# GpSimd adds the squared norms for six of eight column banks, two more tiles of the last sweep run inside the search, and the weights come one block earlier

### What does this kernel compute?

```python
z = _lap_mul(A, x) @ W1 + b1            # 4096 x 128
z = leaky_relu(z, 0.1)
sq = sum(z * z, -1)
d2 = maximum(sq[:, None] + sq[None, :] - 2.0 * (z @ z.T), 0.0)
S = exp(-sqrt(d2 + 1e-10) / 2.0)
S = where(ranks < 4, S, 0.0)            # ranks of each row, largest S first
A2 = S + A
d = 1 / sqrt(sum(A2, -1))
out = (d[:, None] * (A2 @ (d[:, None] * x))) @ W2 + b2
```

### Which lines change?

GpSimd adds the squared norms for three of the four chunks (columns 0 to 3071) instead of two; TensorE leaves the fourth product out for these. The widened norms of the third chunk are made behind block 5 with two products and one more copy and lie in the buffer of a kept tile (half 0, tile 14), which the last sweep therefore loads from HBM like the others. 17 instead of 15 tiles are early (new ones behind blocks 23 and 27), so 47 are late. The weights of a group are made one block earlier: ScalarE's part after the copies of a group's second following block instead of the third, its root after those of the third instead of the fourth, with GpSimd's sums moved likewise.

```diff
--- before.py
+++ after.py
@@ -24,9 +24,9 @@
 BODY = 8
 PEELED = 16
 LOOPS = (NK - PEELED) // BODY
-EARLY = 15
+EARLY = 17
 DISTS = 3
-SPREAD_AT, ADD_FROM, ADDED = 4, 6, 2
+SPREAD_AT, ADD_FROM, ADDED = 4, 6, 3
 NEAR = 8
 AHEAD_HI = 4
 RAW, HI, LO = 4, 4, 2
@@ -166,20 +166,22 @@
     return next(g for g, (first, n) in enumerate(SETTLED) if first <= t < first + n)
 
 
-RINGED = [[t for t in range(NK) if t not in KEPT[h]] for h in range(2)]
+LENT = (0, KEPT[0][2])
+STILL = [[t for t in KEPT[h] if (h, t) != LENT] for h in range(2)]
+RINGED = [[t for t in range(NK) if t not in STILL[h]] for h in range(2)]
 EARLY_TILES = RINGED[0][:EARLY]
-AFTER = dict(zip((9, 10, 11, 12, 13, 14, 15, 17, 18, 19, 21, 22, 24, 25, 26), EARLY_TILES))
+AFTER = dict(zip((9, 10, 11, 12, 13, 14, 15, 17, 18, 19, 21, 22, 23, 24, 25, 26, 27), EARLY_TILES))
 assert len(AFTER) == EARLY and all(settled_in(t) <= (k - 9) // GROUP for k, t in AFTER.items())
 RUNWAY = RINGED[0][EARLY:EARLY + 4]
-LATE = ([(0, t) for t in KEPT[0]] + [(1, t) for t in KEPT[1]] + [(0, t) for t in RUNWAY]
+LATE = ([(0, t) for t in STILL[0]] + [(1, t) for t in STILL[1]] + [(0, t) for t in RUNWAY]
         + [(0, t) for t in RINGED[0][EARLY + 4:]] + [(1, t) for t in RINGED[1]])
 LAST_IN = [(LAST + h, [t for h_, t in LATE if h_ == h][-1]) for h in range(2)]
 FIRST = {0: EARLY_TILES[0], 1: KEPT[1][0]}
-LOADED = [(0, t) for t in EARLY_TILES] + [(h, t) for h, t in LATE if t not in KEPT[h]]
-
-
-
-NEAR_IN = {14: (0, 0), 20: (0, 1), 26: (0, 2), 32: (0, 3), 38: (1, 0), 44: (1, 1), 48: (1, 2)}
+LOADED = [(0, t) for t in EARLY_TILES] + [(h, t) for h, t in LATE if t not in STILL[h]]
+
+
+
+NEAR_IN = {13: (0, 0), 19: (0, 1), 25: (0, 2), 31: (0, 3), 37: (1, 0), 43: (1, 1), 46: (1, 2)}
 FOLD_IN = 35
 COPY_AFTER, FOLD_AFTER = 18, 20
 
@@ -293,6 +295,7 @@
         bias = {"last": sb("bias_last", [P, P])}
         bias.update({n: before_search(P) for n in ("swish", "embed", "ball")})
         ball_bias = bias["ball"]
+        sq_more = kept_tiles[LENT][:, 0:2 * BANK]
         bb = sb("bb", [P, 8])
         stats = before_search(6 * NK).rearrange("p (k s) -> p k s", s=6)
         SMALL = 35
@@ -827,6 +830,9 @@
                 if k == SPREAD_AT:
                     act.wait_ge(sq_spread, 1)
                     nc.scalar.activation(sq_wide[:], acc(0), ACT.Copy, scale=2.0).then_inc(sq_kept, 1)
+                if k == SPREAD_AT + 1:
+                    act.wait_ge(sq_spread, 2)
+                    nc.scalar.activation(sq_more, acc(0)[:, 0:2 * BANK], ACT.Copy, scale=2.0).then_inc(sq_kept, 1)
 
             def fold_out(e, pieces):
 
@@ -890,9 +896,9 @@
             for k in range(NK):
                 leave(k)
                 g = k // GROUP - 1
+                if g >= 0 and k % GROUP == 1:
+                    weigh(g)
                 if g >= 0 and k % GROUP == 2:
-                    weigh(g)
-                if g >= 0 and k % GROUP == 3:
                     root(g)
             for g in range(NG - 1, NSG):
                 weigh(g)
@@ -1324,20 +1330,22 @@
             def add_squares(k):
 
                 if k == ADD_FROM:
-                    pool.wait_ge(sq_kept, 1)
+                    pool.wait_ge(sq_kept, 2)
                 for c in range(ADDED):
                     cols = slice(2 * BANK * c, 2 * BANK * (c + 1))
                     pool.wait_ge(zz_out, 4 * k + c + 1)
-                    nc.gpsimd.tensor_tensor(dist[k % DISTS][:, cols], dist[k % DISTS][:, cols], sq_wide[:, cols], ALU.add
+                    nc.gpsimd.tensor_tensor(dist[k % DISTS][:, cols], dist[k % DISTS][:, cols],
+                                            sq_wide[:, cols] if c < 2 else sq_more, ALU.add
                                             ).then_inc(sq_added, 1)
 
             pool.wait_ge(neg_done, 1)
             for h in range(2):
                 add_bias(h)
-            for k in range(ADD_FROM, NK):
-                add_squares(k)
+            for k in range(ADD_FROM - 1, NK):
+                if k >= ADD_FROM:
+                    add_squares(k)
                 g = k // GROUP - 1
-                if k % GROUP == 2:
+                if k % GROUP == 1 and g >= 0:
                     total(g)
                 if k % GROUP == 0 and g >= 1:
                     settle(g - 1)
@@ -1418,11 +1426,13 @@
                 if k > 0:
                     ins.then_inc(zz_done, 1)
 
-            def spread_squares():
+            def spread_squares(banks):
 
                 pe.wait_ge(zz_out, 4 * SPREAD_AT - 2)
-                for b in range(4):
-                    ins = nc.tensor.matmul(ps[:, b, :], two_rows[:], sq_row[:, b * BANK:(b + 1) * BANK], start=True, stop=True)
+                if banks[0] > 0:
+                    pe.wait_ge(sq_kept, 1)
+                for b in banks:
+                    ins = nc.tensor.matmul(ps[:, b % 4, :], two_rows[:], sq_row[:, b * BANK:(b + 1) * BANK], start=True, stop=True)
                 ins.then_inc(sq_spread, 1)
 
             def first_squares(c):
@@ -1545,10 +1555,12 @@
                     if k > 0:
                         distances(k, c)
                 if k == SPREAD_AT:
-                    spread_squares()
+                    spread_squares(range(4))
+                if k == SPREAD_AT + 1:
+                    spread_squares((4, 5))
                 if k in AFTER:
                     if AFTER[k] == FIRST[0]:
-                        pe.wait_ge(sq_kept, 1)
+                        pe.wait_ge(sq_kept, 2)
                     whole(LAST, AFTER[k])
             for n, (h, t) in enumerate(LATE):
                 if h == 1 and t == FIRST[1]:
```

### What did one profiled run look like?

The page is one execution under the profiler, slowest core; times in us unless marked ns, Lnnn a source line. Parts: engine busy times, 40 slices in busy tenths (PEclk is TensorE's granted clock), DMA queues, the critical chain, the costliest instruction groups (busy, mean ns, idle before and its releaser), DMA issues.

```text
span 1683.0 us, 19258 instructions
## 1 busy us (share of the span) xinstructions
PE 1603.7 (95%) x6570; PEld 1181.5 (70%) x6570; DVE 1344.7 (80%) x1151; ACT 1130.8 (67%) x1311; POOL 297.4 (18%) x262
## 2 busy tenths in 40 slices
PE   3699898999999999999999999999998999999998
PEld 3377676778878777877778687777786666654454
DVE  6788889878888888888888888888789999991122
ACT  7878877777867878877767667766565556552232
POOL 4000000000000000000000000000016555667775
PEclk9799999999999999999999999999999999999999
DMA  5499896989889898989889796988400332129996
GB/s 192 176 356 362 303 382 220 356 320 353 325 328 367 294 373 299 378 329 376 329 317 374 279 378 249 372 314 319 190 1 26 107 106 82 38 98 366 344 322 236
DMA packets 76332, 460.00 MB, mean 273 GB/s; under 512 B 9376, under 2 KB 19040, under 8 KB 22112
## 3 DMA queue, kind: packets, MB, share of 16 engines
q1 hardware_dynamic: 72160, 450.62, 72.4%
q0 software_dynamic: 4096, 8.40, 1.5%
HBM read 454.75 MB, written 4.19 MB: 273 GB/s over the span
## 4 chain that ended last, share of the span: by engine, by line
PE 75%; DVE 12%; ACT 6%; DMA 4%; issue 3%; ACTq 0%; SPq 0%; DVEq 0%
PE ps L1514 50%; PE ps L1442 13%; DVE lo L979 5%; DMA raw<-adj_t 3%; PE ps L1413 3%; PE ps L1415 2%; PE ps L1414 2%; PE ps L1375 2%; ACT hi L731 2%; DVE sm L1207 2%; DVE sm L1202 2%; PE ps L1417 1%; ACT operand L649 1%; DVE sq_wide L935 1%; ACT operand L758 1%
## 5 line engine op out<-in xcount | busy, mean ns | idle before, releaser
L979 DVE TENSOR_TENSOR lo<-raw,hi 128x2048 fp32r<-128x2048 f32 x345 | 789.0, 2290 | 145.8 <-PE ps L1514 106.8
L1514 PE MATMUL ps<-hi,split_x 128*128 128x512 f32 x2896 | 720.5, 391 | 0.0
L1514 PEld LDWEIGHTS ps<-hi,split_x 128*128 128x128 f32 x2896 | 545.1, 188 | 118.6
L731 ACT CAST hi<-raw 128x2048 fp32r<-128x2048 f32 x230 | 437.8, 1913 | 160.1 <-DMA raw<-adj_t 143.2
L1514 PE MATMUL ps<-lo,split_x 128*128 128x512 f32 x1448 | 407.2, 403 | 23.0 <-DVE lo L979 21.7
L1514 PEld LDWEIGHTS ps<-lo,split_x 128*128 128x128 f32 x1448 | 259.3, 188 | 113.6 <-issue 49.6
L728 ACT ACTIVATE hi<-raw 128x2048 fp32r<-128x2048 f32 x123 | 235.6, 1917 | 68.1 <-DMA raw<-adj 34.6
L1322 POOL TENSOR_TENSOR res<-res,bias_last 128x2048 f32<-128x2048 f32 x2 | 9.2, 4614 | 1178.5 <-DVE neg_sq L1250 1178.5
L1442 PE MATMUL ps<-raw,operand 128*128 128x512 f32 x472 | 206.3, 592 | 0.0
L1442 PEld LDWEIGHTS ps<-raw,operand 128*128 128x128 f32 x472 | 89.1, 190 | 103.7 <-issue 102.4
L1358 POOL DMA_INDIRECT operand<-rows,sm x128 | 122.0, 953 | 41.2 <-issue 37.2
(11 more groups left out here) (215 smaller groups left out, 1420.1 us busy)
## 6 DMA issues: line engine op xcount, KB each, us to landing
raw<-adj_t SPq DMA_DIRECT2D x354, 1024.0 KB, 5.4
raw<-adj SPq DMA_DIRECT2D x64, 1024.0 KB, 5.1
kept<-adj_t SPq DMA_DIRECT2D x5, 1024.0 KB, 9.7
operand<-rows,sm POOLq DMA_INDIRECT x128, 4.8
rows<-operand SPq DMA_DIRECT2D x7, 256.0 KB, 5.7
out<-res SPq DMA_DIRECT2D x7, 256.0 KB, 8.0
rows<-operand SPq DMA_DIRECT2D x1, 192.0 KB, 2.1
out<-res SPq DMA_DIRECT2D x1, 192.0 KB, 2.1
```

The source lines that it names most:

```text
L731: nc.scalar.copy(hi[:, n % HI, :], tile).then_inc(hi_ready, 1)
L979: nc.vector.tensor_tensor(lo[:, n % LO, :], loaded(s, t), hi[:, n_hi % HI, :].bitcast(F32), ALU.subtract).then_inc(lo_ready, 1)
L1514: ins = nc.tensor.matmul(ps[:, 4 * half + b, :], w, tile[:, b * BANK:(b + 1) * BANK], start=(t == 0 and j == 0), stop=True, skip_group_che ...
```

### What were the times without the change?

| | |
|---|---|
| median of three runs | 1683.69 (1680.12 to 1685.29) |
| profiled execution, its own time | 1684.8 |
| its span in the profile | 1683.0 |
| busy: PE, DVE, ACT, POOL | 95%, 80%, 67%, 18% |
| 1340 to 1380, in the search: PE, DVE, ACT, POOL busy | 40.00, 39.86, 23.49, 25.45 of 40 |
| 1460 to 1500, end of the search | 37.83, 35.26, 29.79, 29.74 of 40 |
| 1580 to 1620, late tiles | 40.00, 5.80, 12.15, 30.25 of 40; DMA 0.96, 341 GB/s |
| indirect gather, issue to landing | 4.8 median |

### What was expected?

The gathers were to set the end: 5.4 from VectorE's waits and 2.3 from TensorE made -7.7 at most, less 1 to 1.5 for latency and loads, giving 1677.2, range 1673.5 to 1681.5.

### What happened to the run time?

The kernel needs nearly the same time, 0.24% less.

The changed kernel takes 1680.13 (median of 20 runs, 1676.68 to 1687.43) against 1684.49 (20 runs) for the kernel before: ratio 0.9976, 95% interval 0.9965 to 0.9988, so some 4.0 faster (the medians lie 4.4 apart). Its profiled execution took 1678.63, with a span of 1676.8.

The account below looks back on a forecast made before the run.

Parts of the forecast that it names:

- VectorE's waits would vanish: In the search: earlier weights put the root ahead of the inversion, VectorE loses 5.4 of waits, gathers start about 5 earlier.
- GpSimd's load of 8.0 a block: In the search: three additions, 7.1 a block, about 8.0 with sums and scaling, still under VectorE's 8.86.
- 1 to 1.5 off for the third addition's latency and the loads that replace the lent tile: Before the last MAX8 and in the tile loads: 1 to 1.5 taken off the gain of at most 7.7.
- an overrun of GpSimd, 9.7 in one block: Last groups: GpSimd overruns 8.86, delays MAX8 by 2 to 3 in several, 1688 in all; slower given 0.05.
- The additions themselves: On GpSimd in the search: 2.38 per addition, three a block.
- TensorE's stream would end some 10 earlier and come off the path: TensorE: search ends 3 to 4 earlier, two fewer late tiles save 6.9, so the gathers set the end.
- The gathers' slack of 2.3: End of the kernel before: gathers' results summed at 1676.3 instead of 1678.6, so 2.3 was held for TensorE.

### Why was the prediction right, and where it was not?

**The outcome.** I forecast 1677.2, 6.5 faster, in a range of 1673.5 to 1681.5; measured were 1680.13, ratio 0.9976 (0.9965 to 0.9988), 4.0 faster. The direction and the range held; the gain is some 60% of what I forecast. That it fell into the range is in part luck. The sum had the gathers start 5.4 earlier and set the end, with 2.3 won because TensorE's stream would come off the path. The gathers started no earlier, that term was 5.0 and not 2.3 (with it the same sum would have said 10.4), and the gain came out of TensorE's stream, which stayed on the path.

**The main cause.** TensorE is rid of the fourth product, the one that adds the squared norms, for one more chunk: 26 x 2 products of 0.23, some 12 in all. With only that undone (the third chunk's norms back on TensorE, tiles and weights as changed) the kernel took 1684.04, ratio 1.0003, and the gain was gone: TensorE ended the search 8.4 later than in the changed kernel, VectorE waited for its chunks, up to 3.21 ahead of a MAX8, and the gathers, 2.6 later, ended the chain. With only the weights put back to their old blocks it took 1678.98, ratio 0.9966, as much gain as with the full change. With 15 early tiles in place of 17 it took 1677.46, ratio 0.9955: the two more tiles add nothing to the gain and seem to cost some of it (the intervals, 0.9938 to 0.9971 and 0.9965 to 0.9988, just touch).

**VectorE's waits would vanish: wrong in sum.** The step was that, with the weights made one block earlier, the waits of 0.77, 2.13 and 2.50 for ScalarE's root go and the gathers start some 5 earlier. These waits did go, but the earlier weights were not needed for it: with the weights at their old blocks none came back. The root that VectorE had waited 2.50 for was then done at 1491.0, 2.1 ahead of its inversion, though VectorE had also waited 2.60 for GpSimd just before; without that wait the root would have been some 0.5 late, an estimate from these rows, and not 2.50. ScalarE makes the root behind its copies of TensorE's chunks, and with the products gone it came to this one 273.0 from the start of the search (VectorE's first instruction of it) instead of 278.0. The earlier weights would have been enough too: with the products back and the weights early VectorE waited for chunks and for no root.

In their place came waits of 3.24 and 2.43 for GpSimd, and the first gather stood at 292.3 from the start of the search, against 292.1 before. The prediction held GpSimd's load of 8.0 a block against VectorE's 8.86, which is right as long as each block has a MAX8 and a place search (FIND_INDEX8). The places of the last three blocks, 29 to 31, are found after all three MAX8, so that these can follow each other at some 4.4; GpSimd was done with the three blocks at 1479.3, 1487.1 and 1494.0, 7.8 and 6.9 apart, and VectorE waited for the difference. I had taken 1 to 1.5 off for the third addition's latency and the loads that replace the lent tile; the waits for GpSimd alone were 5.7.

Whether GpSimd is ahead enough by then hangs on the tiles. A block with an early tile costs TensorE 9.5 (26 products of 0.23 and a tile of 3.43; two such tiles in a row started at 1418.11 and 1427.64) against VectorE's 8.86, so each further tile hands the last blocks over later, and from block 28 on GpSimd ran without a gap. Either part undone removes the waits: with GpSimd's third addition left out (which leaves those norms out of the distances) the gathers started at 286.3 and the kernel took 1675.73, ratio 0.9950; with 15 early tiles and all three additions GpSimd started on block 28 7.2 earlier, and the gathers also started at 286.3. The prediction had named an overrun of GpSimd, 9.7 in one block, as the way to a slower kernel; it came in the last blocks, and took part of the gain.

The additions themselves were priced well: 2.38 forecast, 2.35 to 2.42 measured for 1024 columns. The Trainium skill, "GPSIMD Engine Reference", section 3.1, gives 4497 ns on GpSimd and 2293 ns on VectorE for an addition of 2048 float32 columns. This case nearly agrees: an addition of 128 x 2048 took 4603 ns on GpSimd (L1328), and a subtraction of that size 2291 ns on VectorE (L985).

**TensorE's stream would end some 10 earlier and come off the path: wrong.** TensorE did finish the search 4.0 earlier, as forecast, and had two tiles, 6.9, less behind it. But the place search of block 29, whose end frees the two buffers that the next tiles are loaded into, ended no earlier from the start of the search (293.1 against 293.0), and until then TensorE had only four kept tiles, one fewer than before because of the lent one, and two loaded ones to fill the time. It stood for 5.1, and came back at the lower clock, which cost 3.2 more: 4.0 + 6.9 - 8.3 = 2.6 earlier. The trace shows it at the last group of eight products with which TensorE adds the sums of neighbours, at 451.4 against 454.0. That is most of the 3.3 by which the span from the start of the search is shorter, as TensorE's stream still led the chain; another 0.6 is in its last four products, 0.50 a pair instead of 0.80. The granted clock was 1.00 up to the wait, then 0.69 and 0.63 in two windows of 5, then 1.00 again. The Trainium skill says in "TensorE: Matmul & The Clock Gate", section "What's actually happening", that the array's default is the throttled clock, and that activity releases it; these rows agree. I had foreseen a loss for the loads that replace the lent tile, without this size.

With 15 early tiles the same sum comes out the other way: the wait ended 5.9 earlier, 3.0 of slow clock was saved, and two more tiles cost 6.9, so that TensorE's stream ended 2.0 earlier than in the changed kernel, though more of it lay behind the search.

**The gathers' slack of 2.3: mis-sized.** The step was that in the kernel before the gathers' results would have been ready 2.3 before TensorE took them up. I took the median landing of 4.8 for the last gather. The last ones landed 2.5 to 2.6 after issue, and scaling and sums took 1.3 and 0.7 where I had 1.6 and 0.9, so before the change they would have been summed by 1669.02 + 2.6 + 1.3 + 0.7 = 1673.6 instead of 1678.6: a slack of 5.0. In the changed kernel about 1.6 of it is left (1666.67 + 2.7 + 2.0 = 1671.4, summed at 1673.0), so both streams end nearly together. That is why finding the places of block 29 first, which cut TensorE's wait from 5.1 to 1.9 and moved the gathers only 0.3, gained nothing: the kernel took 1682.41, ratio 0.9992, with the gathers at the end of the chain.

**What stays open.** With the norms in the split operand's buffer, tile 14 kept, and one early tile behind block 28 instead of 24, the kernel took 1678.34, ratio 0.9954, which is 3.7 less than the changed kernel by the ratios and 2.6 by the spans from the start of the search. How much of that belongs to the kept tile and how much to the place of the early tile was not separated. Nor was the third chunk's move run alone, with neither tiles nor weights, and the earlier weights were not taken back in the kernel with 15 early tiles, where no wait for GpSimd could hide a late root.

### What carries over to other kernels?

When one engine's time is freed in a stage that another paces, look at the last blocks of the stage before filling it: work put there arrives late at every engine behind, and one with little room to spare (here GpSimd, 8.0 of 8.86) hands the lateness on to the end. Ask too whether the last blocks run at the pace of the others: here VectorE could take the last three at 4.4 each, and an engine that was fast enough for 8.86 was not fast enough for that. Buffers that come free at a fixed event set how much work must be in hand until then; finishing early without it turns into a wait, and here the wait of 5.1 was paid again with 3.2 of slow clock. And when two profiles are compared for a few microseconds, align them at the start of the changed stage: here 2.9 of 6.2 was not the change's.

### What was not expected of the hardware?

A stand of 5.1 cost TensorE 3.2 more at the lower clock, in the middle of a stream of back-to-back products; with the places of block 29 found first, sixteen products behind a stand of 4.9 near the end took 3.78 instead of 1.99. The stand of 1.9 in the kernel with 15 early tiles left the granted clock at 1.00 in the windows from 1500 to 1525, while one of 1.9 with the places of block 29 found first was followed by 0.71 in a window of 5.

The landing of an indirect gather took longer beside the loads of the tiles: over all 128 the median was 4.8 before and 5.1 after, and 2.5 to 2.8 for the last ones, when the loads had ended (in the changed kernel 5.8 at the least from 1511 to 1516 at a DMA share of 1.02, and 2.6 from 1660 to 1663 at 0.27).
